# Gates loaded per stage, first modulation in quarters with filler matmuls, and new orders for a four-stage conditioned sequence block

### Which function is being tuned?

```python
# x: (32, 128, 512) float32, t: (32, 512), mask: (32, 128)
def L0(x, t, mask):
    shift, scale, gate = split(silu(t) @ ada_w + ada_b, 3)
    norm = where(m, layernorm(x) * (1 + scale) + shift, 0)
    ssm = where(m, gelu(norm @ ssm_w1 + ssm_b1) @ ssm_w2 + ssm_b2
                 + gelu(norm @ bwd_w1 + bwd_b1) @ bwd_w2 + bwd_b2, 0)
    x = x + gate * ssm
    shift, scale, gate = split(silu(t) @ ffada_w + ffada_b, 3)
    h = gelu_tanh((layernorm(x) * (1 + scale) + shift) @ ff_w1 + ff_b1)
    return x + gate * (h @ ff_w2 + ff_b2)

def L1(x, t):
    shift, scale = split(t @ wt_attn + bt_attn, 2)
    xn = (layernorm(x) * ln1_w + ln1_b) * (1 + scale) + shift
    q, k, v = xn @ wq + bq, xn @ wk + bk, xn @ wv + bv     # 16 heads of 32
    x = x + (softmax(q @ k.T / sqrt(32)) @ v) @ wo + bo
    shift, scale = split(t @ wt_ffn + bt_ffn, 2)
    xn = (layernorm(x) * ln2_w + ln2_b) * (1 + scale) + shift
    return x + gelu(xn @ w1 + b1) @ w2 + b2                # 2048 hidden

return L1(L0(x, t, mask), t)
```

### Which lines change?

The order of the stream, of the loads and of all engines' steps is new. The gates are multiplied per stage (`gate`), stored and spread to all partitions one stage at a time, where before one set of sums served both. The first modulation is done in quarters: unit `ada` 0 to 3 each hold one block of 128 columns of shift and scale over the whole depth, so that each unit by itself gives a quarter of the table; tiles 0 and 1 are rounded and modulated block by block, and the first `m1` begins block by block. The first two weight slots are rounded in halves, and remainders may be taken by VectorE as well. 35 filler transposes (`warm`) stand between TensorE's first steps. ScalarE runs a one-element activation ahead of the first use of a function. Bias rows arrive already repeated over the partitions, in three loads; x tiles 2 and 3 are loaded after unit 7, before after unit 5. The last tile is finished and stored in two halves.

```diff
-
-ADA_FF, ADA_GATES = 2, 1
-STREAM = ([("ada", _n) for _n in range(0, 4)] + [("w", _n) for _n in range(0, 8)] + [("ada", _n) for _n in range(4, 12)]
-          + [("w", _n) for _n in range(8, 15)] + [("ada", 12)] + [("w", 15)] + [("ada", _n) for _n in range(13, 16)] + [("w", 16)]
-          + [("ada", _n) for _n in range(16, 20)] + [("w", _n) for _n in range(17, SLOTS)])
-STORE_GATES_AT, SPREAD_GATES_AT = 19, 20
+SPLIT = 2
+
+ADA_FF = 2
+FIRST_GATE, FIRST_ADA = KC, 2 * KC
+STREAM = [(_kind, _n) for _kind, _numbers in (
+    ("ada", range(0, 4)), ("w", range(0, 8)), ("ada", range(8, 12)), ("ada", range(4, 6)), ("w", range(8, 12)), ("ada", range(6, 8)), ("w", range(12, 15)), ("ada", range(12, 13)), ("w", range(15, 16)), ("ada", range(13, 16)), ("w", range(16, 17)), ("ada", range(16, 20)), ("w", range(17, 40))
+) for _n in _numbers]
+
+def staging_places(count, early, places, base):
+
+    place_of, before, last = [], {}, {}
+    for q in range(count):
+        place = q % places if q < early else min(range(base), key=lambda p: last[p])
+        if place in last:
+            before[q] = last[place]
+        last[place] = q
+        place_of.append(place)
+    return place_of, before, last
+
+EARLY_UNITS, STAGING_PLACES = 40, 5
+PLACE_OF, UNIT_BEFORE, LAST_UNIT = staging_places(len(STREAM), EARLY_UNITS, STAGING_PLACES, STAGING)
 STREAM_AT = {unit: q for q, unit in enumerate(STREAM)}
...
+ROW_GROUPS = {"rows_ssm": ("ssm_b2", "bwd_b2"), "rows_ff": ("ff_b2",), "rows_att": ("bv", "bo", "b2")}
+ROW_VECTORS = tuple(name for group in ROW_GROUPS.values() for name in group)
...
 PE_STEPS = """
-ada:0@0 ada:1 turn:0@1 ada:2 ada:3 turn:1@2 ada_turn:0@3 m1_start:0@0 m1:0 m1:1@3 m1:2@1 m2_start:0 m2:0 m2_start:1 m2:1 m1:3@2 m2_start:2 m2:2
...
-m2_start:61 m2:61 m1:62@1 m1:63@3 m2_start:62 m2:62 m2_start:63 m2:63
+warm:0 warm:1 warm:2 warm:3 warm:4 warm:5 warm:6 warm:7 turn:0@0 quarter:0 warm:8 warm:9 warm:10 warm:11 warm:12 quarter_turn:0 warm:13 quarter:1
+warm:14 warm:15 warm:16 warm:17 quarter_turn:1 quarter:2 warm:18 warm:19 warm:20 warm:21 quarter_turn:2 quarter:3 turn:1@1 warm:22 warm:23 warm:24
+quarter_turn:3 warm:25 warm:26 m1_block:0@2 m1_block:1 m1_block:2 warm:27 warm:28 warm:29 warm:30 m1_block:3 m1_start:0 warm:31 warm:32 warm:33
+m1_start:1@3 warm:34 m1:0 m1:1 m1:2@0 m2_start:0 m2:0 m1:3@1 m2_start:1 m2:1 m2_start:2 m2:2 m2_start:3 m2:3 m1:4@2 m1:5@3 m1:6@0 m2_start:4 m2:4
...
 ACT_STEPS = """
-silu:0 normalise:0 normalise:1 hi:0 modulate:1 hi:1 hi:2 gelu:0 hi:3 gelu:1 hi:4 gelu:2 hi:5 hi:6 gelu:3 hi:7 gelu:4 gelu:5 normalise:2 normalise:3
...
-gelu:47 gelu:48 gelu:49 gelu:50 gelu:51 gelu:52 gelu:53 gelu:54 gelu:55 gelu:56 gelu:57 gelu:58 gelu:59 gelu:60 gelu:61 gelu:62 gelu:63
+load_silu:0 silu:0 load_gelu:0 normalise:0 first_hi:0 first_mod:0 normalise:1 first_hi:1 first_mod:1 first_hi:2 first_mod:2 hi_a:0 hi_b:0 first_hi:3
+first_mod:3 hi_a:1 hi_b:1 hi:2 hi:3 gelu:0 gelu:1 gelu:2 hi:4 hi:5 gelu:3 hi:6 hi:7 gelu:4 gelu:5 gelu:6 normalise:2 gelu:7 modulate:2 normalise:3
+modulate:3 x_hi:3 hi:8 gelu:8 gelu:9 hi:9 hi:10 gelu:10 gelu:11 hi:11 gelu:12 gelu:13 gelu:14 normalise:4 normalise:5 hi:12 hi:13 modulate:5 gelu:15
...
-split_h:41 split_h:42 split_h:43 split_h:44 split_h:45 split_h:46 split_h:47 split_h:48 split_h:49 split_h:50 split_h:51 split_h:52 split_h:53
-split_h:54 split_h:55 split_h:56 split_h:57 finish:12 finish:13 split_h:58 split_h:59 split_h:60 split_h:61 split_h:62 split_h:63 finish:14 finish:15
+cond:0 bq:0 stats:0 quarter_rows:0 stats:1 quarter_table:0 quarter_rows:1 quarter_table:1 quarter_rows:2 quarter_table:2 quarter_rows:3 first_hi:0
+first_hi:1 first_hi:2 quarter_table:3 first_mod:0 first_hi:3 first_mod:1 first_mod:2 first_mod:3 first_lo:0 first_lo:1 first_lo:2 stats:2 stats:3
+split_h:0 split_h:1 split_h:2 mask:0 split_h:3 split_h:4 split_h:5 split_h:6 split_h:7 x_hi:2 x_lo:2 gates:0 ada_rows:2 x_lo:3 table:2 split_h:8
...
-bias:13 lo:31 divide:12 divide:13 rstd:14 divide:14 divide:15 bias:14 lo:32 rstd:15 lo:33 bias:15 lo:34 lo:35 lo:36 lo:37 lo:38 lo:39
+neg_half:0 rstd:0 rstd:1 lo_a:0 lo_b:0 lo_a:1 lo:2 lo:3 lo_b:1 lo:4 lo:5 lo:6 lo:7 add_b2:0 rstd:2 rstd:3 lo:8 lo:9 lo:10 lo:11 rstd:4 rstd:5 lo:12
+lo:13 lo:14 lo:15 rstd:6 rstd:7 lo:16 lo:17 rstd:8 rstd:9 bias:8 bias:9 lo:18 lo:19 lo:20 lo:21 lo:22 lo:23 lo:24 lo:25 rstd:10 rstd:11 bias:10
+bias:11 divide:0 divide:1 divide:2 divide:3 lo:26 lo:27 divide:4 divide:5 divide:6 divide:7 lo:28 rstd:12 lo:29 bias:12 divide:8 divide:9 divide:10
...
+"""
+SP_STEPS = """
+consts:0 x:0 unit:0 x:1 unit:1 unit:2 unit:3 unit:4 unit:5 unit:6 unit:7 x:2 x:3 unit:8 unit:9 late:0 unit:10 unit:11 unit:12 b2:0 unit:13 unit:14
+unit:15 unit:16 unit:17 unit:18 store:0 unit:19 unit:20 spread:0 unit:21 unit:22 ffb:0 unit:23 unit:24 unit:25 unit:26 unit:27 unit:28 store:1 unit:29
+unit:30 rows:0 spread:1 unit:31 unit:32 unit:33 unit:34 unit:35 unit:36 unit:37 unit:38 unit:39 unit:40 unit:41 unit:42 unit:43 unit:44 unit:45
+unit:46 unit:47 unit:48 unit:49 unit:50 unit:51 unit:52 unit:53 unit:54 unit:55 unit:56 unit:57 unit:58 unit:59 out:0 out:1 out:2 out:3 out:4
 """
...
+            def store_gates(item):
+
+                sp.wait_ge(gates_copied, item + 1)
+                for part in range(GROUPS):
+                    sp.dma_start(gates_dram[item][:, part * P:(part + 1) * P],
+                                 gates[part * COND_COLS:part * COND_COLS + BPC, item, :]).then_inc(gates_stored[item], 16)
+
+            def spread_gates(item):
+                sp.wait_ge(gates_stored[item], 16 * GROUPS)
+                sp.dma_start(gate_rows[item].rearrange("p t d -> p (t d)"),
+                             gates_dram[item].rearrange("(a t) d -> a (t d)", a=1).to_broadcast([P, BPC * D])).then_inc(gate_loaded[item], 16)
...
+            def store_out(n):
+
+                tile, part = min(n, BPC - 1), slice(0, D) if n < BPC - 1 else slice((n - BPC + 1) * HALF_D, (n - BPC + 2) * HALF_D)
+                if n == BPC - 1:
+                    sp.wait_ge(last_half, 1)
+                else:
+                    sp.wait_ge(x_final, BPC * FFN + tile + 1)
+                sp.dma_start(out[tile][:, part], x[:, tile, part]).then_inc(out_stored, 16)
...
+            def warm(n):
+                if n == 0:
+                    pe.wait_ge(consts_loaded, 16)
+                nc.tensor.transpose(warmed, ident, ident)
+
+            def quarter(j):
+
+                if j == 0:
+                    pe.wait_ge(silu_done, 1)
+                if j >= 2:
+                    pe.wait_ge(quarter_copied, j - 1)
+                pe.wait_ge(*loaded(STREAM_AT["ada", j]))
+                weight = staged(STREAM_AT["ada", j])
+                for k in range(KC):
+                    last = nc.tensor.matmul(sums[j % 2][k * COND_COLS:(k + 1) * COND_COLS, :], silu[:, k, :],
+                                            weight[:, k * HALF_D:(k + 1) * HALF_D], start=True, stop=True)
+                last.then_inc(quarter_done, 1)
+
+            def quarter_turn(j):
+
+                pe.wait_ge(quarter_copied, j + 1)
+                if j:
+                    pe.wait_ge(quarter_table, j)
+                for c in range(2):
+                    at = (2 * j + c) * BPC
+                    last = nc.tensor.matmul(picked[:, at:at + BPC], ada_rows[:, c * P:(c + 1) * P], pick, start=True, stop=True)
+                last.then_inc(quarter_turned, 1)
+
+            def first_block(k):
+
+                target = take_bank("m1", 0) if k == 0 else bank("m1", 0)
+                pe.wait_ge(first_hi_act, k + 1)
+                pe.wait_ge(first_hi_dve, k + 1)
+                if k == 0:
+                    pe.wait_ge(*rounded(0, 0))
+                products(target[:, 0:HTOK], [(slot(0, HI)[:, k * P:(k + 1) * P], tokens(0, HI, k))], first=k == 0)
+
+            def gate(n):
+
+                item, second = divmod(n, 2)
+                target = bank("gate", n - 1) if second else take_bank("gate", n)
+                pe.wait_ge(*loaded(STREAM_AT["ada", FIRST_GATE + n]))
+                weight = staged(STREAM_AT["ada", FIRST_GATE + n])
+                for k in range(2 * second, 2 * second + 2):
+                    for part in range(GROUPS):
+                        at = (k % 2) * D + part * P
+                        last = nc.tensor.matmul(target[part * COND_COLS:(part + 1) * COND_COLS, 0:P], silu[:, k, :], weight[:, at:at + P],
+                                                start=k == 0, stop=k == KC - 1)
...
+            def load_table(column, function):
+
+                act.wait_ge(neg_half_done, 1)
+                nc.scalar.activation(table_room[:, column:column + 1], neg_half[:, :], function)
+
+            def high_part(i, part):
+                act.wait_ge(*loaded(STREAM_AT["w", i]))
+                columns = slice(part * D, (part + 1) * D)
+                nc.scalar.activation(slot(i, HI)[:, columns], staged(STREAM_AT["w", i])[:, columns], ACT.Copy).then_inc(hi_half[part], 1)
+
```

(159 more changed lines are left out.)

234 lines of the change are left out of this document (118 added, 116 removed).

### What did one profiled run look like?

The page is one execution under the profiler, slowest core; times in us unless marked ns, Lnnn a source line. Parts: engine busy times, 40 slices in busy tenths (PEclk is TensorE's granted clock), DMA queues, the critical chain, the costliest instruction groups (busy, mean ns, idle before and its releaser), DMA issues.

```text
span 293.5 us, 6074 instructions; the slowest of 8 cores (289.6 to 293.5 us)
## 1 busy us (share of the span) xinstructions
PE 270.7 (92%) x1992; PEld 234.9 (80%) x1992; DVE 119.6 (41%) x276; ACT 159.4 (54%) x387; POOL 135.2 (46%) x102
## 2 busy tenths in 40 slices
PE   1447999999999999999999999699999999999994
PEld 0137876898897978989889887589889889998883
DVE  0272114483283417547284356883344111112212
ACT  2246633266776526893775978694373663224221
POOL 0255980026496126899441599973360495000000
PEclk9999899999999999999999999999999999999999
DMA  6989858799864767435300035120040010000101
GB/s 174 319 275 231 236 171 280 229 280 113 320 209 152 261 256 274 143 145 192 98 0 2 0 107 183 49 100 1 2 144 2 0 71 2 0 2 0 64 11 71
DMA packets 11438, 37.94 MB, mean 129 GB/s; under 512 B 1408, under 2 KB 1680, under 8 KB 11152
## 3 DMA queue, kind: packets, MB, share of 16 engines
q1 hardware_dynamic: 11408, 37.55, 41.2%
HBM read 36.48 MB, written 1.06 MB: 128 GB/s over the span
## 4 chain that ended last, share of the span: by engine, by line
PE 79%; DMA 9%; POOL 4%; issue 2%; DVE 2%; SPq 1%; ACT 1%; DVEq 0%; POOLq 0%; ACTq 0%
PE banks L388 42%; PE wide L450 27%; DMA staging<-stream_dram 6%; POOL weights L813 3%; DMA bias_rows<-bwd_b_dram 3%; PE banks L413 2%; PE banks L401 2%; PE wide L531 2%; PE wide L523 2%; PE banks L542 1%; SPq L329 1%; DVE oT L789 0%; DVE bn L653 0%; POOL bias_rows L826 0%; DVE x_tiles L757 0%
## 5 line engine op out<-in xcount | busy, mean ns | idle before, releaser
L388 PE MATMUL banks<-xn,weights 128*128 128x256 f32 x960 | 126.1, 288 | 5.6 <-ACT weights L570 3.7
L388 PEld LDWEIGHTS banks<-xn,weights 128*128 128x128 f32 x960 | 121.5, 195 | 10.9 <-issue 9.0
L813 POOL TENSOR_TENSOR weights<-staging,weights 128x1024 fp32r<-128x1024 f32 x40 | 95.0, 2399 | 58.3 <-ACT weights L570 58.3
L450 PE MATMUL wide<-weights,h 128*128 128x512 f32 x384 | 95.3, 397 | 0.2 <-issue 0.2
L450 PEld LDWEIGHTS wide<-weights,h 128*128 128x128 f32 x384 | 70.8, 191 | 14.9 <-issue 1.6
L603 ACT ACTIVATE h<-banks,consts 128x256 fp32r<-128x256 f32 x64 | 30.3, 474 | 68.5 <-PE banks L388 43.6
L682 DVE TENSOR_TENSOR h<-banks,h 128x256 fp32r<-128x256 f32 x64 | 27.0, 423 | 85.1 <-ACT banks L604 85.0
L570 ACT ACTIVATE weights<-staging 128x1024 fp32r<-128x1024 f32 x40 | 41.6, 1069 | 19.9 <-DMA staging<-stream_dram 16.8
L604 ACT ACTIVATE banks<-banks,consts 128x256 f32<-128x256 f32 x64 | 28.3, 443 | 0.0
L832 POOL TENSOR_TENSOR probs<-probs,inv 128x512 f32<-128x512 f32 x16 | 16.5, 1041 | 20.1 <-DVE inv L778 20.1
L623 ACT ACTIVATE probs<-wide,negmax 128x128 f32<-128x128 f32 x64 | 22.5, 406 | 2.1 <-DVE negmax L768 2.0
(11 more groups left out here) (54 smaller groups left out, 180.4 us busy)
## 6 DMA issues: line engine op xcount, KB each, us to landing
staging<-stream_dram SPq DMA_DIRECT2D x60, 512.0 KB, 5.2
x_tiles<-x_dram SPq DMA_DIRECT2D x4, 256.0 KB, 9.4
probs<-gate_rows SPq DMA_DIRECT2D x1, 1024.0 KB, 7.3
probsT<-gate_rows SPq DMA_DIRECT2D x1, 1024.0 KB, 10.4
out_dram<-x_tiles SPq DMA_DIRECT2D x4, 256.0 KB, 2.1
bias_rows<-ssm_b_dram SPq DMA_DIRECT2D x1, 256.0 KB, 7.6
bias_rows<-bwd_b_dram SPq DMA_DIRECT2D x1, 256.0 KB, 9.2
bias_rows<-ff_b_dram SPq DMA_DIRECT2D x1, 256.0 KB, 11.7
```

The costliest lines, as they stand in the source:

```text
L388: done = nc.tensor.matmul(target, lhs, rhs, start=first and s == 0, stop=last and s == len(steps) - 1)
L450: return nc.tensor.matmul(wide[:, HALF_TILES * half + tile, :], h[:, g % H_RING, a, tile * P:(tile + 1) * P], slot(i, b)[:, D:2 * D], star ...
L813: nc.gpsimd.tensor_tensor(slot(i, LO), staged(STREAM_AT["w", i]), f32(slot(i, HI)), ALU.subtract).then_inc(lo_done, 1)
```

### How long did it take before?

| | us |
|---|---|
| median of 3 runs | 295.15 (294.29 to 296.02) |
| profiled execution, its own time | 295.39 |
| span of the profiled core (slowest of 8) | 293.5 |
| spans of all cores | 289.6 to 293.5 |
| TensorE (PE) busy | 270.7 (92%) |
| VectorE (DVE) / ScalarE (ACT) / GpSimd (POOL) busy | 119.6 / 159.4 / 135.2 |
| HBM read | 36.48 MB, 128 GB/s over the span |

### Faster or slower?

The kernel now needs 0.6% more time.

The changed kernel takes 297.57 us (median of 13, 295.20 to 299.65) beside 295.25 us of the kernel before (median of 13, 293.63 to 296.35). The ratio is 1.006, 95% interval 1.0035 to 1.0086: slower by 0.6%, where 2.6% less time was forecast. Ratios, and the medians beside them, leave out executions in which the cores of one die ran longer at a lower clock, or which took over 1.5% more than the fastest of the same kernel.

What follows compares the result with a forecast made beforehand. The prediction took TensorE to bound the kernel from about 48 us, with the change acting mostly ahead of that. Its terms summed as 295.2 - 3.5 - 4 - 0.3 = 287.4 us, range 283 to 293.

Steps and rivals of the forecast that it cites:

- The first product starts 3.5 us sooner: Front, until 20.52 us: quarter tables, halved roundings and later x tiles 2 and 3 start the first main product 3.5 us sooner.
- Stalls and low clock up to 48 us return 4 us: TensorE, 20.5 to 48 us: some 6 us lost to late slots and lower clock; fewer loads, early Gelu, filler return 4.
- The last tile in halves gives 0.3 us: End of the kernel: finishing and storing the last tile in halves gives some 0.3 us.
- TensorE bounds the rest: From about 48 us on: TensorE bounds the kernel, busy for all 40 us from 200 to 240 us at clock 1.00.
- The Silu table load: Front, before the first main product: this load of 1.28 us leaves the path.
- The other side of the forecast: Front: transfers no sooner, filler ahead of ready products, later rows and gates; 1 to 2 us added, 297 us; slower 0.07.

### Why was the prediction wrong?

**The main cause.** The changed kernel begins with one chain of small steps on TensorE: the turn (transposing) of x, then four times a quarter's sums, fillers and the transposing of the sums. The first quarter stands in TensorE's list behind the first turn, which waits for ScalarE's normalised x until 8.0 to 9.7 us over the cores, so it starts at 9.0 to 10.7 us; the kernel before began on its first unit at 5.8 to 8.6 us. From there each quarter takes 2.04 us in cores where TensorE has reached its full rate by about 13 us and 2.89 us where it hasn't. In the profiled execution the first main product came at 18.3 to 19.8 us in five cores and at 21.9 to 22.8 us in three, with spans of 286.2 to 290.3 us and 292.4 to 296.0 us. The kernel before had 19.8 to 21.5 us and 289.6 to 293.5 us. The time is that of the slowest core, so a gain in five cores counted for nothing and the loss in three set it.

What shows the cause is the kernel with the first quarter ahead of the turn and six fillers fewer: all eight cores had the first product by 20.54 us, the slowest core fell from 295.8 to 293.9 us, that of the kernel before, and the ratio from 1.006 to 0.9995. With a sixth staging place besides, the slowest core took 291.1 us, as the kernel before with six places (291.0). Taking all fillers out left no quick core (fastest 288.9 us instead of 286.4) and the time at 1.0044; ten more fillers lowered the share of spans at 292 us or more from 48 to 30% and gave 1.0004, but did not secure the rate in all cores.

The first product explains only part of the distance between quick and slow cores: 3.6 of the 8.5 us between cores 1 and 2 of the changed kernel. Behind it core 2 waited for late weight slots (1.79 us the longest) and worked 3.4 us at half the clock, where core 1 did neither. With the front mended all first products lay between 19.4 and 20.5 us, and still one core of each neighbouring pair (0-1, 2-3, 4-5, 6-7) took 287.0 to 288.4 us and the other 292.6 to 293.3.

**"The first product starts 3.5 us sooner": the step that failed.** The forecast took the start to be bound by whole units, the table's late completion and loads. The start was read from what is waited for, and the new chain was never added up on TensorE: a turn that ends at 10.2 us and four times 2.9 us make about 21.8 us, later than 20.5 us. Rows of the kernel before had the two main parts at the rate of the start (1.08 us for eight such matmuls, 1.08 us for a turn). The measured start was 0.7 to 2.2 us sooner in five cores and 1.4 to 2.2 us later in three, against 20.52 us. The filler was sized about right: from the first quarter to the first product it was 12.6 us with filler (10.15 to 22.75) and 11.5 us without (9.86 to 21.34), both at the low rate. What was missed is the rest of the chain.

**"Stalls and low clock up to 48 us return 4 us": failed too.** That 6 us were lost there was read from the slowest core alone. Core 4 of the kernel before, at 289.6 us, had no such wait. From the first product to the last matmul that core takes 265.5 us (20.23 to 285.73) and the changed kernel's core 1 takes 264.3 (19.17 to 283.51): 1 us came back. In the slow cores nothing did: 269.1 us before (core 0, 20.52 to 289.63) and 269.3 after (core 2, 22.75 to 292.00). There the seventh weight slot is asked for later than before, at 31.3 to 32.2 us and not at 22 to 24. One reason is in GpSimd's list: the halved second slot gives up its staging place only after the remainders of the third and the fourth. A sixth staging place removed the wait: ratio 1.006 to 0.9953, the slowest core 3.5 us shorter. But it gave the kernel before 0.55% as well (0.9945, 0.9898 to 0.9993) and 2.9 us on the slowest core, so late slots are a fault of both kernels and a smaller part of their difference; of the 1.9 us between the slowest cores, 1.3 us remained with six places in both. The share that the order of the halves alone has stays open: swapping it gave 1.0031 (0.9981 to 1.0081).

**"The last tile in halves gives 0.3 us": no gain.** From the last matmul's end to the end of the span it was 3.9 us before (289.63 to 293.5) and is 4.0 us after (292.0 to 296.0); the halves only add one step of VectorE (0.41 us) and one store.

**What held.** TensorE bounds the rest: from 200 to 260 us it is busy without a gap after as before. The Silu table load went ahead as meant (at 1.24 us in core 2, 4.05 before). The other side of the forecast named filler ahead of ready products and 297 us, the time that came, but held it for a chance of 7%; it gave as reasons transfers and later rows as well. The transfers did not hold the first product, as another order of TensorE's steps with six fillers fewer moved it while the loads stayed in order.

**The rate at the start.** The same eight matmuls take 1.08 us at first and 0.64 us later, a filler transpose 0.28 and 0.165 us, and the eight cores of the changed kernel, with one program, went over between about 12 and 25 us. In a core of the kernel with ten more fillers the windows give a granted clock of 0.50 (1.2 GHz) where the eight take 1.08 us. The Trainium skill, "TensorE: Matmul & The Clock Gate", Part 1 on the HAM clock gate, says that "the default state is throttled, and activity releases the throttle", to 1.2 and 2.4 GHz, and that the moment of release differs between runs of one kernel. This case agrees on the two levels and on the differing moment. Activity alone did not bring the release soon: core 2 worked almost without a gap from 9.13 us and went over only at about 25. It weighs much here, as the slowest core of eight decides.

### What carries over to other kernels?

Before a start-up is cut into finer steps, add the new chain up on the engine that runs it, at the rate that the rows show for a cold TensorE, and see where its first step stands in that engine's list: a step whose data has landed must not stand behind one that waits. Read the rows of every core and not of the slowest alone, since a change that makes some cores faster and others slower is lost where the slowest counts. Filler that is to raise TensorE's rate costs least where the engine is idle, and its effect must be looked for in all cores: ten more there gave 1.0004 for 1.006, but left four of the eight cores of the profiled execution late. Where cores with equal starts still end apart, look at their loads before looking at TensorE again.

### What did the runs show of the hardware?

- TensorE at the low rate for the whole front is not seen in the clock of the changed kernel's windows: they give 1.00 for core 2 from 10 to 22 us, while eight quarter matmuls take 1.08 us (0.64 in core 1 in the same window). That these are the durations of the low level shows where the clock had risen once and fallen again: with ten more fillers core 7 has a granted clock of 0.50 from 12 to 24 us, and the same eight at 1.08 us. Where a row shows 0.50 later, eight products that elsewhere take 1.2 us or less took 2.05 us. Durations of the same operation are the surer witness.
- Core 2 had TensorE at work almost without a gap from 9.13 us on and reached the high rate only at about 25 us; core 1, with the same work from 9.04 us, reached it by 13 us. With ten more fillers one core had TensorE at work from 3.53 to 7.57 us and idle for the 2.04 us before 9.61; it had the high rate at 9.61 us and the low one from about 10.8 us on, while at work.
- Equal loads asked for at the same moment did not land together: two neighbouring cores asked for 512 KB at 29.55 us, and the engine that waited for it could begin at 33.01 us in one and at 35.34 in the other. In 34 of 36 pairs of neighbours (first quarter ahead of the turn, nine executions) one core was under 290.3 us and the other above.
